# Chunk loops written out as a straight-line program, and indirect transfers that read their indices from the long-lived tiles

## What was changed

`chunks` becomes a plain Python loop, so that every engine's program holds all 49 chunks with constant addresses and semaphore values. The helpers that add a semaphore increment in each looped chunk (`settle`, `gate`) go. The copies into `IC`, their semaphore and its wait go, and each indirect transfer takes its index column directly from `SRC`, `IDX2`, `GDST`, `ENDN` or `ENDO`.

```diff
     def chunks(eng, body, peel=1):
-        for k in range(peel):
-            for j in range(U):
-                body(k, j)
-        with eng.Fori(peel, NCH // U - 1) as k:
-            for j in range(U):
-                body(k, j)
-        for j in range(U):
-            body(NCH // U - 1, j)
-        body(NCH // U, 0)
+        for c in range(NCH):
+            body(c // U, c % U)
 
     def sync_wait(sp, sem, value):
 
         at_least(sp, sem, value)
-        if not isinstance(value, int):
-            settle(sp, turns["sync"])
-
-    def gate(eng, name, count):
-
-        if not isinstance(count, int):
-            settle(eng, turns[name])
...
-                    pool.tensor_copy(IC[b][:, 0:4], index[:, bass.ds(c * G, G)]).then_inc(ic, 1)
-                    if l == 0:
-                        pool.tensor_copy(IC[b][:, 4:8], GDST[:, bass.ds(c * G, G)]).then_inc(ic, 1)
-                    pool.wait_ge(ic, (c + 1) * (2 if l == 0 else 1))
-                    settle(pool, turns["pool"])
                     for g in range(G):
                         pool.indirect_dma_start(
                             out=SR[b][:, g, :], out_offset=None, in_=source,
-                            in_offset=bass.IndirectOffsetOnAxis(ap=IC[b][:, g:g + 1], axis=0),
+                            in_offset=bass.IndirectOffsetOnAxis(ap=index[:, c * G + g:c * G + g + 1], axis=0),
                             element_offset=0).then_inc(s_ld[b], 16)
...
                         at_least(pool, sc[b], q * 64)
-                        pool.tensor_copy(IC[b][:, 0:4], ENDN[:, bass.ds(c * G, G)]).then_inc(ic, 1)
-                        pool.wait_ge(ic, c + 1)
                         pool.wait_ge(nw, c + 1)
-                        settle(pool, turns["pool"])
                         for g in range(G):
                             pool.indirect_dma_start(
-                                out=T2[:, :], out_offset=bass.IndirectOffsetOnAxis(ap=IC[b][:, g:g + 1], axis=0),
+                                out=T2[:, :], out_offset=bass.IndirectOffsetOnAxis(ap=ENDN[:, c * G + g:c * G + g + 1], axis=0),
                                 in_=NEW[b][:, g, :], in_offset=None, bounds_check=EP + N - 1, oob_is_err=False).then_inc(sc[b], 16)
```

More of the change, by code:

```diff
@@ L58, in at_least @@
     eng.wait_ge(sem, value)
-def settle(eng, turns):
-    eng.sem_inc(turns, 1)
 def program(nc, x, src, dst, eattr, etype, W0, as0, ad0, b0, W1n, W1e, a1, W2, b2, g2, be2,
@@ L104, in end_phase @@
         nc.all_engine_barrier()
-    turns = {name: lasting(f"turns_{name}") for name in ("pool", "sync", "vector", "tensor")}
     HT = sb("HT", [P, EP], F32)
@@ L149, in program @@
     IDX2 = sb("IDX2", [P, NT], I32)
-    IC = [sb(f"IC{i}", [P, 8], I32) for i in range(2)]
     IT = sb("IT", [P, 8], F32)
@@ L567, in dense_dve_first @@
             dve.wait_ge(d_bn, d0 + 1)
-            gate(dve, "vector", d0)
         if ok0:
@@ L776, in phase_a @@
             ("s_rows", "d_rows", "d0_stored", "logits_stored", "ud_stored", "edges_loaded"))
-        (s_tr, d_tr, e_tr, s_xt, d_xt, e_xt, s_cen, d_cen, s_u, d_u_, lg_pe, lg_ev, s_st, d_st, ic, fl) = (
+        (s_tr, d_tr, e_tr, s_xt, d_xt, e_xt, s_cen, d_cen, s_u, d_u_, lg_pe, lg_ev, s_st, d_st, fl) = (
             sem(f"a{l}_{n}") for n in ("s_transposed", "d_transposed", "e_transposed", "s_evacuated", "d_evacuated",
                 "e_evacuated", "s_centred", "d_centred", "s_u", "d_u", "logits", "logits_evacuated", "s_stats",
-                "d_stats", "index_columns", "flag_bias"))
+                "d_stats", "flag_bias"))
         x_ld = [sem(f"a{l}_x_loaded{i}") for i in range(4)]
@@ L814, in body @@
                                 out=DR[b][:, g, :], out_offset=None, in_=source,
-                                in_offset=bass.IndirectOffsetOnAxis(ap=IC[b][:, 4 + g:5 + g], axis=0)).then_inc(d_ldr[b], 16)
+                                in_offset=bass.IndirectOffsetOnAxis(ap=GDST[:, c * G + g:c * G + g + 1], axis=0)).then_inc(d_ldr[b], 16)
                     if ph is not None:
@@ L1010, in body @@
                         te.wait_ge(d_xt, c + 1)
-                        gate(te, "tensor", c)
                         for g in range(G):
@@ L1406, in phase_c @@
             ("weights_loaded", "mask_loaded", "rows_loaded", "rows_stored", "rows_scattered"))
-        (hp, ms, ag, zm, ze, zr, el, tp, nw, ic, fl) = (sem(f"c{l}_{n}") for n in
+        (hp, ms, ag, zm, ze, zr, el, tp, nw, fl) = (sem(f"c{l}_{n}") for n in
             ("projected", "messages", "summed", "below_zero", "exp", "above_zero", "elu", "turned", "rows_new",
-             "index_columns", "slot_column"))
+             "slot_column"))
         with nc.Block() as block:
@@ L1816, in measure @@
                     dve.wait_ge(bz, c + 1)
-                    gate(dve, "vector", c)
                     for g in range(G):
@@ L1954, in phase_last @@
         sq, nb = sem("l_squares"), sem("l_plus_beta")
-        (hd, xh, sm, gs, gd, mp, sp_, so, ag, qq, sd, rz, o, nw, ic) = (sem(f"l_{n}") for n in
+        (hd, xh, sm, gs, gd, mp, sp_, so, ag, qq, sd, rz, o, nw) = (sem(f"l_{n}") for n in
             ("h_dst", "x_plus_h", "both_summed", "s_weighted", "d_weighted", "messages", "self_message", "self_evacuated", "summed",
-             "centred", "std", "rstd", "scaled", "rows_new", "index_columns"))
+             "centred", "std", "rstd", "scaled", "rows_new"))
         QL = [Q[:, 2 * i:2 * i + 2, :].rearrange("p a (b f) -> p (a b) f", b=2) for i in range(2)]
@@ L2153, in scatter @@
                     at_least(pool, sc[b], q * 64)
-                    pool.tensor_copy(IC[b][:, 0:4], ENDO[:, bass.ds(c * G, G)]).then_inc(ic, 1)
-                    pool.wait_ge(ic, c + 1)
                     pool.wait_ge(nw, c + 1)
-                    settle(pool, turns["pool"])
                     for g in range(G):
                         pool.indirect_dma_start(
-                            out=out, out_offset=bass.IndirectOffsetOnAxis(ap=IC[b][:, g:g + 1], axis=0),
+                            out=out, out_offset=bass.IndirectOffsetOnAxis(ap=ENDO[:, c * G + g:c * G + g + 1], axis=0),
                             in_=NEW[b][:, g, :], in_offset=None, bounds_check=N - 1, oob_is_err=False).then_inc(sc[b], 16)
```

## What the kernel has to compute

```python
h = jnp.maximum(_layernorm(x), 0.0)
x = x + _L0_gnn_ref(h, edge_index, ...)      # attention over edges, 4 heads of 32, elu
h = jnp.maximum(_layernorm(x), 0.0)
x = x + _L1_gnn_ref(h, edge_index, edge_attr_64, ...)   # attention with edge features
h = jnp.maximum(_layernorm(x), 0.0)
x = x + _L2_gnn_ref(h, edge_index, edge_type_8, ...)    # one of 8 matrices per edge, layernorm
h = jnp.maximum(_layernorm(x), 0.0)
x = x + _L3_gnn_ref(h, edge_index, ...)      # attention with self loops, 4 heads of 128
```

## Where the time went without the edit

| | |
|---|---|
| Time | 4532.09 us, median of 3 (4531.82 to 4541.57) |
| Span of the profiled execution | 4530.8 us, 62655 instructions |
| Busy | VectorE 3421.9 us (76%), TensorE 3005.7 us (66%), GpSimd 2775.9 us (61%), ScalarE 2284.2 us (50%) |
| DMA | 752.23 MB moved, of it 141 instruction packets with 1.33 MB |
| GpSimd, idle before an indirect transfer until the index copy was done | 39.7 us (phase A, layer 0), 119.4 us (phases A, layers 1 to 3), 43.5 us (phase C, layer 0), 4.6 us (phase C, layer 3) |
| Stages, roughly (us from the start) | A0 78 to 630, C0 740 to 1070, A1 1130 to 1640, C1 1860 to 2190, A2 2190 to 2610, C2 2680 to 3540, A3 3575 to 3880, C3 3980 to 4510 |

### Its profile

One profiled execution on the slowest core, in us unless ns is written; L12 is line 12 of the kernel. 1 busy time (PEld: TensorE's weight loads), 2 busy tenths in 40 slices (PEclk: granted clock), 3 DMA queues, 4 the chain that ended last, 5 costly groups with the idle time before them and its releaser, 6 DMA issues. The chain is left out here.

```text
span 4530.8 us, 62655 instructions
## 1 busy us (share of the span) xinstructions
PE 3005.7 (66%) x8663; PEld 1416.4 (31%) x8663; DVE 3421.9 (76%) x11837; ACT 2284.2 (50%) x6945; POOL 2775.9 (61%) x2661
## 2 busy tenths in 40 slices
PE   2555542444988855677677767777777688378886
PEld 1222211111433323344344433333333333133343
DVE  3333336554899979999888979999999522489997
ACT  0222211112777746888788856666666554223332
POOL 2777742775655524555677757666676566157777
PEclk9878875555999976777676768888888799689998
DMA  3888864664444434666444434444444244288885
GB/s 95 258 256 258 259 190 122 178 172 122 129 126 125 127 103 142 180 180 181 150 140 138 140 117 145 140 146 143 142 147 140 87 141 141 81 268 281 274 280 196
DMA packets 749215, 752.23 MB, mean 166 GB/s; under 512 B 98800, under 2 KB 531296, under 8 KB 749074
## 3 DMA queue, kind: packets, MB, share of 16 engines
q1 hardware_dynamic: 705170, 663.73, 48.0%
q0 software_dynamic: 43904, 87.17, 7.5%
HBM read 499.57 MB, written 254.16 MB: 166 GB/s over the span
## 5 line engine op out<-in xcount | busy, mean ns | idle before, releaser
L807 POOL DMA_INDIRECT ARENA<-T,IC x588 | 602.3, 1024 | 260.7 <-issue 141.0
L736 PE MATMUL Q<-WW,U3T 128*128 128x256 f32 x1568 | 512.9, 484 | 0.0
L633 POOL TENSOR_TENSOR X<-X,be2b 128x512 f32<-128x512 f32 x196 | 253.5, 1293 | 262.3 <-ACT UU L703 175.0
L736 PEld LDWEIGHTS Q<-WW,U3T 128*128 128x128 f32 x1568 | 356.7, 239 | 164.9 <-issue 107.9
L1740 PE MATMUL BK<-ARENA,W2T 128*128 128x512 f32 x392 | 284.8, 843 | 171.9 <-DVE ARENA L1856 171.9
L670 ACT ACTIVATE U<-X,SMnm,SMr 128x128 f32<-128x128 f32 x784 | 320.9, 481 | 68.3 <-DVE SMnm L557 68.3
L935 DVE BATCH_NORM_STATS2 STS<-ARENA 128x128 f32 (+1 forms) x784 | 169.2, 277 | 202.4 <-DMA ARENA<-T,IC 202.4
L2159 POOL DMA_INDIRECT out_dram<-ARENA,IC x196 | 246.8, 1259 | 119.8 <-DVE ARENA L2123 68.5
L921 DVE TENSOR_TENSOR X<-X,c0b 128x512 f32<-128x512 f32 x196 | 136.4, 697 | 231.9 <-DMA X<-in_x_dram 230.1
L925 DVE BATCH_NORM_STATS2 STS<-ARENA 128x128 f32 (+1 forms) x784 | 169.1, 277 | 175.4 <-DMA ARENA<-in_x_dram,IC 117.5
L999 PE MATMUL BK<-ident,ARENA 128*128 128x128 f32 x588 | 108.8, 316 | 290.5 <-DMA ARENA<-in_x_dram,IC 253.0
(11 more groups left out here) (269 smaller groups left out, 8520.0 us busy)
## 6 DMA issues: line engine op xcount, KB each, us to landing
ARENA<-AL SPq DMA_DIRECT2D x296, 256.0 KB
T<-X SPq DMA_DIRECT2D x196, 258.0 KB, 3.5
ARENA<-T SPq DMA_DIRECT2D x196, 258.0 KB
X<-T SPq DMA_DIRECT2D x196, 258.0 KB
T<-X SPq DMA_DIRECT2D x196, 256.0 KB, 2.8
X<-in_x_dram SPq DMA_DIRECT2D x195, 256.0 KB, 4.2
out_dram<-O SPq DMA_DIRECT2D x195, 256.0 KB, 2.5
T<-ARENA SPq DMA_DIRECT2D x98, 258.0 KB
```

The source lines that it names most:

```text
L633: pool.tensor_tensor(x, x, be2b[:, :].unsqueeze(1).broadcast_to([P, G, F]), ALU.add).then_inc(d_xb, 1)
L736: last = te.matmul(Q[:, g, :], U3T[s5 % 2][:, g * P:(g + 1) * P], WW3[:, :], start=False, stop=g % 2 == 1)
L807: pool.indirect_dma_start(out=SR[b][:, g, :], out_offset=None, in_=source, in_offset=bass.IndirectOffsetOnAxis(ap=IC[b][:, g:g + 1], axis= ...
```

## Forecast, written ahead of the run

It took GpSimd's indirect transfers to bound phase A of layers 0 and 3 and phase C of layer 0, VectorE the other stages. Savings of 35 + 35 + 20 + 20 + 15 = 125 us gave 4407, shaded to 4415 us, range 4350 to 4500.

## Measured

Change in run time: -3.5%.

The kernel after takes 4374.89 us (median of 4, 4365.8 to 4378.57) where the kernel before takes 4535.98 us beside it: a ratio of 0.9646, 95% interval 0.9629 to 0.9663. The profiled executions span 4374.1 and 4530.8 us.

The account below looks back on a forecast made before the run.

Parts of the forecast that it names:

- GpSimd issues one transfer after another and pays 0.71 us more at every chunk in phase A of layer 3.: Layer 3's phase A: 1.01 us between transfers where 0.30 would stand without the copy; 35 us over 49 chunks, counted whole.
- The 0.71 us are the copy and the wait for it.: Layer 3's phase A: a copy of 0.19 us and 0.81 us of waiting make the gap 1.01 instead of 0.30 us.
- In phase A of layer 0, DMA is busy 0.89 and will let through only 20 of the 35 us.: Layer 0's phase A: GpSimd's chain would give 35 us, but with DMA already busy 0.89 only 20 us were counted.
- Phase C of layer 0 gives its 35 us whole.: Layer 0's phase C: the same GpSimd chain as layer 3's phase A, at a DMA share of 0.67, gives 35 us.
- In all other stages the copies are off the path.: Stages other than phase A of layers 0 and 3 and phase C of layer 0: VectorE bounds them; only loops count.
- Of the loops, VectorE's turns in phase A of layer 1 cost about 20 us and all other turns 15.: VectorE's 8 issue waits, 21.6 us, give 20 us; all other loops' turns, about 0.3 us each in layer 3's phase C, 15.
- A straight-line program could be held up by its fetching, up to 4700 us.: Whole kernel: fetching the longer program could cost the bounding engine about 290 us, time near 4700 us; slower given 0.10.

## Afterwards

### Why the prediction was right, and where its steps missed

The main cause of the gain is GpSimd's chain of indirect transfers. Four stages are held by it: phase A of layers 0, 2 and 3 and phase C of layer 0. They give 37.3 + 18.6 + 36.3 + 26.3 = 118.5 us of the 156.7 us by which the profiled span shrank. The kernel before with nothing changed but GpSimd's programs (no index copies, no waits on them, no increments, written out) took 4421.3 us beside 4531.8 us: 110.5 us, ratio 0.9752. VectorE's slow loop turns in phase A of layer 1 are the next largest part.

The prediction was 4415 us, in a range of 4350 to 4500, from a sum of 125 us; it measured 4374.9 us. Direction and mechanism held in the main, but the sum lies 32 us under the 156.7 us, and by misses of both signs. Beside the terms of the sum, phase A of layer 0 gave 17.3 us more, phase A of layer 2, which it put at nothing, 18.6, phase A of layer 1 5.4 and phase A of layer 3 1.3 more, phase C of layer 0 8.7 less, the loops of the other three stages 5.4 less, and 3.2 us lie outside the eight stages. That they partly cancel is luck. Step by step:

- *GpSimd issues one transfer after another and pays 0.71 us more at every chunk in phase A of layer 3.* Held: the stage fell by 36.3 us where 35 were counted, and the gap that followed the copy is now the 0.30 us of any two transfers. TensorE, busy 0.80 of the stage before, is busy 0.95 and hasn't taken over.
- *The 0.71 us are the copy and the wait for it.* Missed in its reason. With copies and waits put back in the straight-line program, the gap after a copy was 0.27 us and the stage took 250.7 us, so the copy costs 8.3 of the 36.3 us. With the semaphore increment between wait and transfer put back as well, the gap was 0.78 us and the stage 277.3 us: 26.6 us are the increment's. The increment without copies cost nothing (242.0 us). So the price belongs to neither part alone. When the wait stands at the transfer itself, the transfer starts 0.27 us after the copy's end; when it stands at another instruction ahead of it, 0.78 to 0.81 us after. That GpSimd prepares the transfer meanwhile in the one case and not in the other is my reading; the traces show only the gaps. The line of the diff that took `settle`, the increment, away looked like bookkeeping and was the larger half of the gain in three stages.
- Phase C of layer 0 bears that out from the other side. With copies and waits put back its gap was 0.78 us without any increment:

```profile
802.10 0.20 POOL L1546 COPY IC<-ENDN 128x4 int32<-128x4 int32 x1
803.09 0.99 POOL L1550 DMA_INDIRECT T<-ARENA,IC  x1 [0.78 <-POOL IC L1546]
```

  There two register moves, made for the transfer's bounds check, stand between the two (at 802.34 and 802.86), and the first of them holds the wait. Where the copy was made but not waited for, the same moves cost nothing: the gap was 0.17 us. The increment added 0.11 us to the gap (0.89 us), and nothing that shows in the stage (309.3 us without and 307.0 with it; two traces of unchanged code differ here by 5.4 us). Over the four stages the increments make 20.2 + 15.4 + 26.6 - 2.3 = 59.9 us (with and without them, copies in place), the copies 18.0 + 3.8 + 8.3 + 22.6 = 52.7 us, and the rest to 118.5, 5.9 us, is what the straight-line kernel with both put back gained over the kernel before. That may be the loops; but 6.0 us of it are in phase C of layer 0, no more than that stage moves by itself.
- *In phase A of layer 0, DMA is busy 0.89 and will let through only 20 of the 35 us.* Missed: 37.3 us came. The 35 were low too: with two copies to a chunk 1.12 us stood between the transfers where 0.30 does after, 40 us in 49 chunks. Nearly all of it came, and the DMA share rose to 0.96 (258 to 274 GB/s). A mean share of 0.89 was no limit yet. *Phase C of layer 0 gives its 35 us whole.* Missed: 26.3 us came. There GpSimd's chain was no longer the only limit after the change: VectorE still waited for scattered tiles to land, and GpSimd, for which the trace of before shows no wait for VectorE between two chunks there, waited 15 times.

```profile
DVE ARENA L1483 <- DMA T<-ARENA,ENDN: 87.3, 32, 6.1
POOL T L1543 <- DVE ARENA L1484: 18.1, 15, 3.6
```

- *In all other stages the copies are off the path.* Missed for phase A of layer 2: 18.6 us, and 20.0 us with only GpSimd changed. VectorE is busier there (395 us of 440), but GpSimd carries the dense additions beside the transfers and had hardly any room: in these 440 us it waited for other engines 29.0 us, and in 421 us after the change 63.7 us. That a late transfer holds up the additions, and these VectorE, is my reading.
- *Of the loops, VectorE's turns in phase A of layer 1 cost about 20 us and all other turns 15.* The waits were there (21.6 us) and went, and that stage gave 25.4 us; that the stage's time came so near is partly luck, as its time in the straight-line kernels ran from 486.1 to 516.0 us for another reason, told below. Its eight turns took 2.8 to 3.7 us from the branch to the next record, every other turn of every engine 0.1 to 0.3 us. The stages without a price for transfers gave 6.9 us (phase C of layer 2), 2.5 (layer 3's) and 0.2 (layer 1's): 9.6 us for the 15, or 15.5 if the 5.9 us above are the loops' too, which isn't shown.
- *A straight-line program could be held up by its fetching, up to 4700 us.* It wasn't. Instruction packets rose from 141 to 301, and no engine but GpSimd has a new issue wait over 2.3 us: one of 5.56 us in phase C of layer 0, whose cause the trace doesn't tell. Fetching hurt in the loop instead. In phase A of layer 1 before, about five instruction packets were fetched in each turn of VectorE's loop; in the loops that turned in 0.3 us none were, but for one or two in a loop's first turn. With only that one program written out, these waits went, and in the unchanged loop of layer 2's phase C nine turns took 3.2 to 3.5 us, with five instruction packets each: 28 us. That loop is the same 300 records a turn in both kernels, so its length alone doesn't decide; what differs is its place in VectorE's program. Where the border lies, no run shows. By the Trainium skill (Runtime: NRT & Kernel Launch, Instruction fetch mechanics), a taken branch whose target isn't in the current window of two pages forces the target page to be fetched before execution goes on; the trace agrees, in that the turns of 2.8 to 3.7 us are those with instruction packets.

The term that the sum left out is the contention of phase A of layer 1. One VectorE operation there (scalar_tensor_tensor, 128x128, inputs in SBUF) took 0.34 us where GpSimd was idle, 0.35 us where it began beside a transfer (one or two executions of a kernel excepted), and 1.1 to 1.4 us where it began beside a GpSimd tensor_tensor. These rows of the kernel before show two such meetings; the four executions in the middle row took 1.30, 1.35, 0.34 and 0.34 us:

```profile
1270.44 1.18 POOL L633 TENSOR_TENSOR X<-X,be2b 128x512 f32<-128x512 f32 x1 [3.87 <-ACT UU L703]
1270.46 3.10 DVE L618 SCALAR_TENSOR_TENSOR X<-UU,SMr,X 128x128 f32<-128x128 f32 x4
1271.58 1.31 POOL L639 TENSOR_TENSOR X<-X,U 128x512 f32<-128x512 f32 x1
```

Each of the slow ones, before and after, ended 0.15 us after the GpSimd addition that it had begun beside. Of the operation's 188 executions 63 began so before and 71 after; its total went from 114.6 to 122.4 us. The stage's time goes with that total. In the kernels whose VectorE program of this stage is written out, the total and the stage were 53.7 and 485.2 us (only that program changed), 53.7 and 486.1 (copies and increments put back), 101.9 and 501.3 (copies put back), 102.2 and 502.0 (copies not waited for), 107.8 and 502.9 (increment alone) and 122.4 and 516.0 (the kernel after). No run held all else fixed and moved only this overlap, so the 30 us between the ends of that row are put down to it by the rows and not by an experiment of its own; of the 69 us of the operation less than half reached the stage. By the Trainium skill (SBUF — State Buffer, Who interferes with whom), a VectorE instruction with two SBUF inputs contends with a GpSimd instruction that reads SBUF, and the one that comes second blocks; the trace agrees, with 1.27 us in the mean for 0.34 and the end 0.15 us after GpSimd's.

### What to carry to other kernels

On an engine that issues indirect transfers back to back, look at the gap ahead of the first transfer of each chunk and at which instruction holds the wait. A semaphore increment between a wait and a transfer stretched the gap from 0.27 to 0.78 us here, register moves in its place had the same 0.78 us, and both cost nothing where there was no wait to sit behind.

For a hardware loop, compare the time from the branch to the next record across loops: the two that took ten times as long as the others here had instruction packets at each turn, and one of them became so by code added ahead of it. So judge a change to one stage by the times of all stages; here a gain of 56 us came with a loss of 28 elsewhere.

### What the runs showed of the hardware that I had not expected

- A loop of 300 records a turn took 0.3 us or 3 us to turn, with nothing in it changed: layer 2's phase C, 0.3 us a turn in one kernel and 3.2 to 3.5 in another, in which more code stands ahead of it.
- The wait for an index copy cost 0.27 us at the transfer and 0.78 to 0.91 us at an instruction ahead of it.
- A mean DMA share of 0.89 rose to 0.96 with no loss: 258 to 274 GB/s in phase A of layer 0.
- A VectorE operation of 0.34 us took 1.1 to 1.4 us beside GpSimd's additions. With less work on GpSimd more of its executions fell beside them (63 before, 71 of 188 after); the kernel with copies and increments back had the stage's best time but one, 486.1 us.
